# A decoder layer on one core: the features' stage written straight, and the ternary weights moved into the cross attention

## The chip, the core and the metric

The kernel runs on one core of a Trainium2 chip. Its engines are TensorE (matrix products and turnings into PSUM), VectorE, ScalarE and GpSimd (element work) and SyncE, whose queue here issues the transfers between HBM and SBUF. Each runs its own list of instructions in order, and they wait for each other on semaphores. The metric is the device time of one execution in microseconds.

## What is computed

x is [2, 2048, 512], 16 heads, three sublayers, each followed by a residual and a layer norm:

```python
paths = sigmoid(x @ Wp + bp)                     # 16 heads x 5 levels
agree = pq * pk + (1 - pq) * (1 - pk)
sim = cumprod(agree, -1).sum(-1) / 5             # causal
x = layernorm(x + (softmax(sim) @ V) @ Wo)
x = layernorm(x + cross_attention(x, ctx, ctx, mask, ...))   # 77 context rows
# bitlinear: rows of x rounded to 8 bits, weights to -1, 0, 1:
scale = 1.0 / clip(mean(abs(w)), 1e-05)
wq = clip(round(w * scale), -1.0, 1.0) / scale
x = layernorm(x + bitlinear(silu(bitlinear(x, w_gate)) * bitlinear(x, w_up), w_down))
```

w_gate and w_up are [2048, 512], w_down is [512, 2048].

## The kernel before

The stages follow each other as blocks; at the end of each all engines meet.

1. **Constants**, then **cross_keys_values**: the context is turned, its keys and values are made. Its SyncE part also issues the first loads of the next stage (w_vz, the weights of values and paths, and the first chunk of each batch).
2. **features_and_values**: eight chunks of 512 rows, the two batches alternating. For each tile of 128 rows TensorE turns x (L390) and projects it with w_vz (L400); ScalarE and VectorE drain it; after four tiles VectorE makes 32 features per head from a tanh (L610 to L620), TensorE turns them (L444), ScalarE keeps them as featT, and SyncE stores v and the features to HBM. Between the chunks the three weight matrices of the feed-forward are made ternary, one per pair of chunks: GpSimd loads a whole matrix in 16 transfers (L547), VectorE sums its magnitudes (L569), TensorE totals the sums over partitions, ScalarE scales and rounds (L490), VectorE clamps to a bf16 ternary tile (L587, L588), TensorE turns it in 64 blocks (L414), and ScalarE copies it to ternaryT (L497).
3. **tree_attention**: 8 items (batch, four heads). SyncE loads keyT, queryT and value of an item from HBM in four chunks of seven transfers (L746 to L750); scores, exponentials, weighing.
4. **cross_attention**: 8 units (chunks) of 512 rows. The work is one list of jobs, the course, written by hand in phase(u); each engine walks the whole list and takes its own jobs, so the list sets the order on every engine, SyncE included. Per unit: load (tree_ctxT, four tree_inverse, mask, x_in: L960, L964, L1143, L1145), scale (VectorE multiplies tree_ctxT by tree_inverse, L972), out (four products with Wo, L1168, and a residual), norm1, turn, query (four products, L1202), scores (TensorE L1208, into PSUM banks 0 to 3; VectorE L1347 to L1352), exp (ScalarE), invert (VectorE L1358, L1359, then GpSimd L1280), softT (TensorE turns the probabilities, L1212, again into banks 0 to 3), weigh, out2, norm2, store, cap (the mask, L1365, L1366), bias (GpSimd). The line around which the change turns reads

```python
jobs += [("exp", u, 2), ("invert", u, 2), ("scores", u, 3), ("query", u + 1, 0), ("query", u + 1, 1),
         ("load", u + 2), ("scale", u + 2), ("query", u + 1, 2), ("exp", u, 3), ("softT", u, 2),
         ("invert", u, 3), ("query", u + 1, 3), ("weigh", u, 2), ("cap", u + 2), ("bias", u + 1)]
```

   On SyncE the load of u+2 waits only for the four out jobs of u+1 and the cap of u+1, which is what it overwrites.
5. **feed_forward**: 32 tiles; gate and up products (L1508), down product (L1516), with ternaryT as the moving side, and transposing DMAs (L1468, L1475) for the rounded rows.

Of the kernel before, what the change touches and what calls it, by code (L numbers as in the profile page):

```python
# [5 lines left out]
ACT = mybir.ActivationFunctionType  # L6
# [74 lines left out]
def build(nc, x, ctx, mask, Wp, bp, Wv, Wo, Wq, bq, Wk, bk, Wv2, bv, Wo2, bo, w_gate, w_up, w_down, out):  # L81
# [5 lines left out]
    with ExitStack() as stack:  # L87
# [7 lines left out]
        core.identityb = sb("identityb", [P, P], BF16)  # L95
# [5 lines left out]

        core.ternaryT = sb("ternaryT", [P, 3, INNER * D // P], BF16)
        core.dequant = sb("dequant", [P, 3])
# [13 lines left out]
        constants(nc, core)  # L117
        features_and_values(nc, core, x, Wp, bp, Wv, (ctx, Wk, bk, Wv2, bv), (w_gate, w_up, w_down))
# [15 lines left out]
        tree_attention(nc, core, Wo, Wq, bq, Wo2, bo)  # L134
        core.res = [sb(f"res{b}", [P, NT, D]) for b in range(B)]
        core.x2_stored = stack.enter_context(nc.semaphore("x2_stored"))
        core.x2_tiles = [sb(f"x2_{n}", [P, D]) for n in range(2)]
        core.x2_loaded = [stack.enter_context(nc.semaphore(f"x2_loaded{n}")) for n in range(U)]
        cross_attention(nc, core, x, mask)
# [3 lines left out]
def constants(nc, core):  # L143
    with ExitStack() as stack:
        made = stack.enter_context(nc.semaphore("constants_made"))
        block = stack.enter_context(nc.Block())

# [15 lines left out]
        @block.vector  # L163
        def _(dve):
            dve.wait_ge(made, 8)
            nc.vector.tensor_copy(core.identity16[:], core.identity[:]).then_inc(made, 1)
            nc.vector.tensor_copy(core.identityb[:], core.identity[:]).then_inc(made, 1)
            dve.wait_ge(made, 10)


def cross_keys_values(nc, core, ctx, Wk, bk, Wv2, bv, load_next):

    B, S2 = core.B, core.S2
    keyT, value = core.xkeyT, core.xvalue
    with ExitStack() as stack:
        def sb(name, shape, dt=F32):
            return stack.enter_context(nc.sbuf_tensor(name, shape, dt))

        def sem(name):
            return stack.enter_context(nc.semaphore(name))

        wk = sb("wk", [P, ND, D])
        wv = sb("wv2", [P, ND, D])
        cs = sb("ctx_rows", [S2, B, D])
        cT = sb("ctx_turned", [P, ND, B * S2])
        bk_col = sb("bk_col", [P, ND])
        bv_all = sb("bv_all", [P, D])
        ctx_loaded, k_loaded, v_loaded = sem("kv_ctx_loaded"), sem("k_weights_loaded"), sem("v_weights_loaded")  # L190
        turned, kept = sem("kv_turned"), sem("kv_kept")
        made, done = sem("kv_made"), sem("kv_done")
        block = stack.enter_context(nc.Block())

        @block.sync
        def _(sp):
            sp.dma_start(cs[:], ctx.rearrange("b s d -> s b d")).then_inc(ctx_loaded, 16)
            sp.dma_start(wk[:], Wk.rearrange("(d p) n -> p d n", p=P)).then_inc(k_loaded, 16)
            with nc.allow_non_contiguous_dma(reason="one bias to a partition"):
                sp.dma_start(bk_col[:], bk.rearrange("(m p) -> p m", p=P)).then_inc(k_loaded, 16)  # L200
            sp.dma_start(wv[:], Wv2.rearrange("(d p) n -> p d n", p=P)).then_inc(v_loaded, 16)
            sp.dma_start(bv_all[:], bv.rearrange("(a n) -> a n", a=1).broadcast_to([P, D])).then_inc(v_loaded, 16)
            load_next(sp)

        @block.tensor
        def _(pe):
            pe.wait_ge(ctx_loaded, 16)
            for b in range(B):
                for d in range(ND):
                    last = nc.tensor.transpose(core.psum[:, b, d * S2:(d + 1) * S2], cs[:, b, d * P:(d + 1) * P],  # L210
                                               core.identity[0:S2, 0:S2])
            last.then_inc(turned, 1)
            pe.wait_ge(kept, B)
            pe.wait_ge(k_loaded, 32)
            for m in range(QUADS):
                for d in range(ND):
                    last = nc.tensor.matmul(core.psum[:, 2 + m, 0:B * S2], wk[:, d, m * P:(m + 1) * P], cT[:, d, :],
                                            start=(d == 0), stop=(d == ND - 1))
                last.then_inc(made, 1)
            pe.wait_ge(v_loaded, 32)  # L220
            for b in range(B):
                for d in range(ND):
                    last = nc.tensor.matmul(core.psum[0:S2, 6 + b, :], cT[:, d, b * S2:(b + 1) * S2], wv[:, d, :],
                                            start=(d == 0), stop=(d == ND - 1))
                last.then_inc(made, 1)

        @block.vector
        def _(dve):
            dve.wait_ge(turned, 1)
            for b in range(B):  # L230
                nc.vector.tensor_copy(cT[:, :, b * S2:(b + 1) * S2],
                                      core.psum[:, b, 0:ND * S2].rearrange("p (d s) -> p d s", s=S2)).then_inc(kept, 1)
            dve.wait_ge(k_loaded, 32)
            for m in range(QUADS):
                dve.wait_ge(made, m + 1)
                for j in range(4):
                    for b in range(B):
                        rows = slice(32 * j, 32 * j + 32)
                        nc.vector.tensor_scalar(keyT[b][rows, m, :],
                                                core.psum[rows, 2 + m, b * S2:(b + 1) * S2], bk_col[rows, m:m + 1],  # L240
                                                None, ALU.add).then_inc(done, 1)
            dve.wait_ge(v_loaded, 32)
            for b in range(B):
                dve.wait_ge(made, QUADS + b + 1)
                nc.vector.tensor_tensor(value[b][:], core.psum[0:S2, 6 + b, :], bv_all[0:S2, :],
                                        ALU.add).then_inc(done, 1)


def features_and_values(nc, core, x, Wp, bp, Wv, cross, weights):
# [9 lines left out]
    B, S = core.B, core.S  # L259
    BLOCKS = core.INNER * D // P // P  # L260
    QB = BLOCKS // NT
    STEPS = S // CH
    NZ = H * DEPTH
    HALF = (D + NZ) // 2
    with ExitStack() as stack:
# [9 lines left out]
        xs = [sb(f"xs{b}", [P, NT, D]) for b in range(B)]  # L275
        w_loaded = sem("vz_weights_loaded")
        x_loaded = [sem(f"x_loaded{b}") for b in range(B)]

        def load_x(sp, b, i):
            sp.dma_start(xs[b][:], x[b].rearrange("(i t p) d -> i p t d", t=NT, p=P)[i]).then_inc(x_loaded[b], 16)  # L280

        def first_loads(sp):
            sp.dma_start(w_vz[:, :, 0:D], Wv.rearrange("(d p) n -> p d n", p=P)).then_inc(w_loaded, 16)
            sp.dma_start(w_vz[:, :, D:D + NZ], Wp.rearrange("(d p) n -> p d n", p=P)).then_inc(w_loaded, 16)
            sp.dma_start(bp_all[:], bp.rearrange("(a n) -> a n", a=1).broadcast_to([P, NZ])).then_inc(w_loaded, 16)
            for b in range(B):
                load_x(sp, b, 0)
# [1416 lines left out]
```

## Time and profile before

| | us |
|---|---|
| median of 3 runs | 1709.02 (1707.23 to 1712.35) |
| the profiled execution, its own time | 1709.75 |
| its span | 1707.9 |
| context keys and values, first loads | 0 to 26 |
| features and values | 26 to 234 |
| waiting for item 0 | 234 to 248 |
| tree attention | 248 to 842 |
| cross attention | 842 to 1345 |
| feed-forward, from its first product | 1358 to 1708 |

The profile is one execution. Times are from the span's start. A row of the timeline gives start, duration, engine and line, and in brackets the idle time of the engine before it and what ended it. Line numbers are those of the kernel before.

### The profile page before, as it was taken

To read this page: it belongs to the slowest core of one execution; us is meant where nothing else is said; L and a number is where in the kernel's file an instruction comes from. 1 tells how busy PE (TensorE), PEld (TensorE's weight loads), DVE (VectorE), ACT (ScalarE), POOL (GpSimd) and SP (SyncE) were. 2 spreads that over 40 slices of the span, in tenths; PEclk is the share of its full clock that TensorE was granted. 3 is DMA by queue.
4 is the path that set the end of the run, shared out by engine and by line. 5 is a ranking of instruction groups with operands and counts; after the bars stand their busy time and mean duration, and the time that the engine had idled before them with its cause. 6 is when DMAs were issued, how large, how long until landed. Compare 5 with 4: busy or idle time off the path is not lost. (4 is left out here: it accounts for less than half of the span.)

```text
span 1707.9 us, 39315 instructions
## 1 busy us (share of the span) xinstructions
PE 1575.5 (92%) x16254; PEld 845.5 (50%) x16254; DVE 1370.1 (80%) x1556; ACT 973.5 (57%) x1166; POOL 301.0 (18%) x324
## 2 busy tenths in 40 slices
PE   7988849999999999999879999999999699999997
PEld 5766624444444444444335555555555344444443
DVE  2876538999999999999747778778777499999995
ACT  1555538999999999999413333323323345555442
POOL 3113000000000000000012132133222123344444
PEclk9999969999999999999889999999998899999999
DMA  7466465516334254442122302321300255444443
GB/s 244 151 182 204 123 154 144 110 46 138 77 85 107 54 133 109 109 96 65 37 79 79 103 26 78 103 65 49 93 26 1 81 96 118 111 111 116 113 111 81
DMA packets 213371, 171.00 MB, mean 100 GB/s; under 512 B 100043, under 2 KB 173771, under 8 KB 213221
## 3 DMA queue, kind: packets, MB, share of 16 engines
q1 hardware_dynamic: 209381, 156.23, 35.5%
q0 software_dynamic: 3840, 12.59, 2.5%
q8 instruction: 117, 1.92, 0.5%
q14 instruction: 33, 0.27, 0.1%
HBM read 105.33 MB, written 42.47 MB: 87 GB/s over the span
## 5 line engine op out<-in xcount | busy, mean ns | idle before, releaser
L871 ACT ACTIVATE probs<-psum 128x1024 f32<-128x1024 f32 (+3 forms) x640 | 532.3, 914 | 55.9 <-PE psum L809 31.5
L914 DVE TENSOR_TENSOR sums<-sums,probs 128x2048 f32<-128x2048 f32 (+2 forms) x224 | 414.6, 1851 | 20.3 <-ACT probs L871 1.1
L805 PE MATMUL psum<-queryT,keyT 128*32 128x512 f16 (+3 forms) x5120 | 339.6, 349 | 24.9 <-DMA value<-v_d 15.1
L821 PE MATMUL psum<-probs,value 128*32 128x512 f32 (+3 forms) x2560 | 297.3, 529 | 17.4 <-ACT numer L877 15.2
L805 PEld LDWEIGHTS psum<-queryT,keyT 128*32 128x32 f16 x5120 | 151.3, 97 | 221.6 <-issue 103.8
L1508 PE MATMUL psum<-ternaryT,xqT 128*128 128x512 bf16 x1024 | 227.7, 381 | 15.2 <-DMA xqT<-xq 12.3
L1539 ACT ACTIVATE hid<-psum,undo 128x512 f32<-128x512 f32 x128 | 87.4, 684 | 156.6 <-PE psum L1508 156.6
L1508 PEld LDWEIGHTS psum<-ternaryT,xqT 128*128 128x128 bf16 x1024 | 100.3, 98 | 138.2 <-DMA xqT<-xq 13.2
L1266 POOL TENSOR_TENSOR rstd<-moments,eps 128x4 f32<-128x4 f32 x16 | 3.2, 198 | 822.7 <-DVE moments L1324 822.7
L400 PE MATMUL psum<-w_vz,xT 128*128 128x296 f32 x512 | 134.0, 415 | 6.0 <-ACT xT L478 6.0
L914 DVE TENSOR_TENSOR sums<-probs 128x2048 f32<-128x2048 f32 (+1 forms) x48 | 105.7, 2202 | 24.2 <-ACT probs L871 24.1
L1168 PE MATMUL psum<-xw_o,cT 128*128 128x512 f32 x256 | 121.8, 620 | 0.7 <-ACT cT L1248 0.7
L1516 PE MATMUL psum<-ternaryT,hqT 128*128 128x512 bf16 x512 | 117.4, 383 | 4.3 <-DMA hqT<-hq 4.3
L1168 PE MATMUL psum<-xw_o,tree_ctxT 128*128 128x512 f32 x256 | 117.5, 610 | 2.3 <-PEq L660 2.3
L1202 PE MATMUL psum<-resT,xw_q 128*128 128x512 f32 x256 | 115.6, 606 | 0.7 <-ACT resT L1241 0.7
L1280 POOL TENSOR_TENSOR soft<-soft,inv 128x1232 f32<-128x1232 f32 x32 | 72.7, 2273 | 244.8 <-DVE inv L1359 244.8
L400 PEld LDWEIGHTS psum<-w_vz,xT 128*128 128x128 f32 x512 | 94.9, 190 | 34.5 <-ACT xT L478 7.9
L809 PE MATMUL psum<-identity,causal 128*32 128x128 f16 x2048 | 110.1, 220 | 0.8 <-issue 0.8
L821 PEld LDWEIGHTS psum<-probs,value 128*32 128x32 f32 x2560 | 78.4, 110 | 62.3 <-ACT probs L871 21.9
L1633 DVE SCALAR_TENSOR_TENSOR hid<-psum,undo,hid 128x512 f32<-128x512 f32 x128 | 95.5, 746 | 15.3 <-PE psum L1508 11.9
L1246 ACT ACTIVATE softT<-psum 77x2048 f32<-77x2048 f32 x32 | 59.8, 1868 | 82.9 <-PE psum L1212 82.8
L1234 ACT ACTIVATE soft<-soft 128x1232 f32<-128x1232 f32 x32 | 39.3, 1228 | 98.4 <-DVE soft L1352 98.4
(117 smaller groups left out, 2030.6 us busy)
## 6 DMA issues: line engine op xcount, KB each, us to landing
keyT<-feat_d SPq DMA_DIRECT2D x128, 128.0 KB, 3.0
queryT<-feat_d SPq DMA_DIRECT2D x64, 256.0 KB, 4.7
xs<-in_x SPq DMA_DIRECT2D x8, 1024.0 KB, 6.2
v_d<-vs SPq DMA_DIRECT2D x32, 256.0 KB, 6.2
feat_d<-featT SPq DMA_DIRECT2D x8, 1024.0 KB, 4.4
value<-v_d SPq DMA_DIRECT2D x32, 256.0 KB, 5.9
ctxT_d<-numer SPq DMA_DIRECT2D x32, 256.0 KB
tree_ctxT<-ctxT_d SPq DMA_DIRECT2D x8, 1024.0 KB, 5.7
```

What stands on the lines that cost most here:

```text
L400: last = nc.tensor.matmul(bank[VZ[t % 2][half]][:, 0:HALF], xT[b][:, t, d, :], w_vz[:, d, half * HALF:(half + 1) * HALF], start=(d == 0), ...
L805: last = nc.tensor.matmul(to[k:k + 32, e, q0:CH], keyT[:, kt // NT, h, keys:keys + 32], queryT[:, qc, h, q0:CH], start=True, stop=not diag ...
L809: last = nc.tensor.matmul(to[k:k + 32, e, q0:q0 + P], core.causal[:, k:k + 32], core.identity16[:], start=False, stop=True)
L821: last = nc.tensor.matmul(psum[32 * h:32 * h + 32, NUM, q0:CH], value[:, kt // NT, kt % NT, 32 * h:32 * h + 32], probs[n % RING][:, h, q0:CH],
L871: nc.scalar.activation(probs[n % RING][:, 2 * u:2 * u + 2, q0:CH], places(n, u)[:, :, q0:CH], ACT.Exp, scale=1.0 / DEPTH).then_inc(exped.s ...
L914: nc.vector.tensor_tensor(into[:, :, q0:CH], other[:, :, q0:CH], tile[:, :, q0:CH], ALU.add)\
L1168: last = nc.tensor.matmul(out, of[:, d, t * P:(t + 1) * P], w[:, d, :], start=(d == 0), stop=(d == ND - 1))
L1202: last = nc.tensor.matmul(bank(k), wq[:, d, t * P:(t + 1) * P], xT[:, d, :], start=(d == 0), stop=(d == ND - 1))
L1508: last = nc.tensor.matmul(psum[:, banks[c % len(banks)], :], xqT[n % 2][:, d, :], w[:, d, c * CH:(c + 1) * CH], start=(d == 0), stop=(d == ...
L1516: last = nc.tensor.matmul(psum[:, DOWN[n % 2], :], hqT[n % 2][:, c, :], downT[:, c, :], start=(c == 0), stop=(c == NI - 1))
L1539: nc.scalar.activation(hid[n % 2][:, c * CH:(c + 1) * CH], psum[:, GATE[c % 2], :], ACT.Silu, scale=undo[n % U][:, 0:1]).then_inc(silu_don ...
L1633: nc.vector.scalar_tensor_tensor(out=part, in0=psum[:, UP[c], :], scalar=undo[n % U][:, 1:2], in1=part, op0=ALU.mult, op1=ALU.mult).then_i ...
```

## The change

- The stage of features is written without loops and takes batch 0 first, then batch 1. The first loads (the first tile of x, w_vz, the other three tiles, the bias) are issued within the block of the constants. There is a second featT buffer.
- The context keys and values are made at the end of that stage, under the features of the last chunk; their copies are ScalarE's. Their weights land in the tiles of Wo and Wq of the cross attention.
- keyT, queryT and value are allocated ahead, and item 0's four chunks are loaded while batch 1 is projected (load_item).
- The ternary weights leave this stage. In the cross attention the course gets further jobs: each matrix is fetched twice in 8 parts of 1024 columns, first for the sums, then, after the total, to be rounded (ScalarE) and clamped (VectorE); a transposing DMA of SyncE turns each part into ternaryT, which TensorE and ScalarE did. There are two natural buffers and one ternary buffer. The 49 groups of jobs are spread behind the jobs query, bias and norm1, about six to a unit.
- Four x2 tiles of the feed-forward lie in tree_inverse.

```diff
-        constants(nc, core)
-        features_and_values(nc, core, x, Wp, bp, Wv, (ctx, Wk, bk, Wv2, bv), (w_gate, w_up, w_down))
...
+            features_and_values(nc, core, x, Wp, bp, Wv, ctx, Wk, bk, Wv2, bv)
+            tree_attention(nc, core, Wo, Wq, bq, Wo2, bo)
...
+        core.x2_tiles = [core.tree_inv[:, n, :] for n in range(NT)]
...
+        def first_loads(sp):
+            for t in range(NT):
+                sp.dma_start(xs[0][:, t], rows_of(0)[:, t]).then_inc(tile_loaded[t], 16)
+                if t == 0:
+                    sp.dma_start(w_vz[:, :, 0:D], Wv.rearrange("(d p) n -> p d n", p=P)).then_inc(w_loaded, 16)
...
+            load_x(1)
+            load_kv()
+            for k in range(CHUNKS):
+                if k + 2 < CHUNKS:
+                    sp.wait_ge(x_turned, NT * (k + 1))
+                    load_x(k + 2)
+                if k:
+                    store_features(k - 1)
+                store_v(k)
+                if k >= PER_BATCH:
+                    c = k - PER_BATCH
+                    stored_chunks(core, sp, c)
+                    load_item(core, sp, 0, c)
+            store_features(CHUNKS - 1)
...
+            for g in range(TILES):
+                k, t = divmod(g, NT)
+                if g + 1 < TILES:
+                    turn(g + 1)
+                project(g)
+                if k and t == 2:
+                    turn_features(k - 1, (0, 1))
+                elif k and t == 3:
+                    turn_features(k - 1, (2, 3))
+            context_keys()
+            context_values()
+            turn_features(CHUNKS - 1, range(NT))
...
+        def weight_jobs():
+            fetches = [("fetch", n, s, again) for n in range(len(weights)) for again in range(2) for s in range(PARTS)]
+            yield fetches[:2]
+            for r, (_, n, s, again) in enumerate(fetches):
+                jobs = [("ternary" if again else "sum", n, s)] + fetches[r + 2:r + 3]
+                if (s, again) == (PARTS - 1, 0):
+                    jobs.append(("total", n))
+                if r + 1 < len(fetches) and fetches[r + 1][3]:
+                    jobs.append(("round",) + fetches[r + 1][1:3])
+                yield jobs
...
+        SPOTS = ("query", "bias", "norm1")
...
+                elif kind == "fetch":
+                    n, s, again = job[1:]
+                    if again:
+                        if s >= 2:
+                            ternary_made.wait(sp, k, ("ternary", n, s - 2))
+                        else:
+                            summed.wait(sp, k, ("sum", n, PARTS - 2 + s))
+                    elif s >= 2:
+                        summed.wait(sp, k, ("sum", n, s - 2))
...
+                elif kind == "ternary":
+                    n, s = job[1:]
+                    ternary_made.wait(sp, k, job)
+                    first = s * BLOCKS * P
+                    sp.dma_start_transpose(core.ternaryT[:, n, first:first + BLOCKS * P].rearrange(
+                        "p (c r) -> p c r", r=P), ternary[:]).then_inc(ternary_turned.sem, 16)
...
+                elif kind == "round":
+                    n, s = job[1:]
+                    natural_loaded[s % 2].wait(act, k, ("fetch", n, s, 1))
+                    weight_scaled.wait(act, k, ("total", n))
...
+                if kind == "sum":
+                    n, s = job[1:]
+                    natural_loaded[s % 2].wait(dve, k, ("fetch", n, s, 0))
...
+                if kind == "ternary":
+                    n, s = job[1:]
+                    rounded.wait(dve, k, ("round", n, s))
+                    if (n, s) != (0, 0):
+                        ternary_turned.wait(dve, k - 1, ("ternary",))
```

On SyncE's queue in the cross attention, before, the loads of two successive units stand like this (mask_in and x_in end a load, x_d is the store of a unit, the names in brackets are the semaphores waited for):

```order
L960 DMA tree_ctxT<-ctxT_d 128x4x512 [waits inverse_stored,cap_made,x_kept_by_dve]
L964 DMA tree_inverse<-inverse_d 32x4x512 x4
L1143 DMA mask_in<-in_mask_BxSxS_ik 128x4x77
L1145 DMA x_in<-in_x 128x4x512
L1155 DMA x_d<-res 128x4x512 [waits ln_normed]
L960 DMA tree_ctxT<-ctxT_d 128x4x512 [waits inverse_stored,cap_made,x_kept_by_dve]
```

On the same queue after the change, from the store of unit 0 to the load of unit 3:

```order
L1101 DMA x_d<-res 128x4x512 [waits ln_normed]
L1090 DMA_TRANSPOSE ternaryT<-ternary 128x8x128 [waits ternary_made]
L1083 DMA natural<-in_L_ffn_w_gate 128x8x128 [waits ternary_made]
L1090 DMA_TRANSPOSE ternaryT<-ternary 128x8x128 [waits ternary_made]
L1083 DMA natural<-in_L_ffn_w_gate 128x8x128 [waits ternary_made]
L1090 DMA_TRANSPOSE ternaryT<-ternary 128x8x128 [waits ternary_made]
L1083 DMA natural<-in_L_ffn_w_gate 128x8x128 [waits ternary_made]
L834 DMA tree_ctxT<-ctxT_d 128x4x512 [waits inverse_stored,cap_made,x_kept_by_dve]
L838 DMA tree_inverse<-inverse_d 32x4x512 x4
```

Three turnings, each behind a wait for VectorE, now stand between the store and the load.

On VectorE before, from the scores of part 3 (psum to soft) over the scaling of tree_ctxT, the sums of the softmax (total) and the cap to the scores of the next unit:

```order
L1352 TENSOR_TENSOR soft<-soft,top 128x1232 [waits x_dve_chain]
L972 TENSOR_TENSOR tree_ctxT<-tree_ctxT,tree_inverse 128x2048 [waits tree_inverse_loaded,tree_ctxT_loaded,scores_shifted]
L1358 TENSOR_REDUCE total<-soft 128x16 [waits x_exped]
L1359 RECIPROCAL inv<-total 128x16 [waits x_dve_chain]
L1365 TENSOR_SCALAR cap<-mask_in 128x308 [waits x_chunk_loaded,sums_inverted]
L1366 TENSOR_SCALAR cap<-cap 128x308 [waits x_dve_chain]
L1347 TENSOR_TENSOR soft<-psum,cap 128x1232 [waits x_made,cap_made]
```

And on VectorE after, the same stretch in a unit with ternary parts:

```order
L1289 TENSOR_SCALAR ternary<-natural 128x1024 [waits ternary_turned,natural_rounded,scores_shifted]
L1290 TENSOR_SCALAR ternary<-ternary 128x1024 [waits x_dve_chain]
L1289 TENSOR_SCALAR ternary<-natural 128x1024 [waits ternary_turned,natural_rounded]
L1290 TENSOR_SCALAR ternary<-ternary 128x1024 [waits x_dve_chain]
L846 TENSOR_TENSOR tree_ctxT<-tree_ctxT,tree_inverse 128x2048 [waits tree_inverse_loaded,tree_ctxT_loaded]
L1289 TENSOR_SCALAR ternary<-natural 128x1024 [waits ternary_turned,natural_rounded]
L1290 TENSOR_SCALAR ternary<-ternary 128x1024 [waits x_dve_chain]
L1344 TENSOR_REDUCE total<-soft 128x16 [waits x_exped]
L1345 RECIPROCAL inv<-total 128x16 [waits x_dve_chain]
```

Two ternary parts stand ahead of the scaling and one behind it; two more follow, before and after the cap.

## Rows read from the trace of the kernel before

**Rows 1.** The page: TensorE's busy tenths in 40 slices.
```profile
PE   7988849999999999999879999999999699999997
```

**Rows 2.** Windows: stretch, length, PE, PEld, DVE, ACT, POOL busy, clock, DMA share, GB/s.
```profile
27.00:45.00 18.00, 17.57 (x79) 13.41 (x78) 1.61 (x7) 3.74 (x9) 11.00 (x15) 1.00 0.95 287
...
90.00:215.00 125.00, 108.38 (x710) 84.38 (x711) 86.75 (x112) 72.41 (x92) 16.31 (x20) 1.00 0.54 164
...
900.00:1150.00 250.00, 250.00 (x1811) 141.42 (x1813) 194.58 (x274) 80.88 (x83) 67.92 (x39) 1.00 0.25 75
```

**Rows 3.** Timeline of the start: start, duration, engine, line, operation.
```profile
6.70 1.29 PE L210 MATMUL psum<-identity,ctx_rows 77*128 77x77 f32 x8 [6.70 <-DMA ctx_rows<-in_ctx]
...
10.52 7.01 PE L217 MATMUL psum<-ctx_turned,wk 128*128 128x154 f32 x32 [2.53 <-DMA bk_col<-in_L_xattn_bk]
...
17.37 7.03 PE L223 MATMUL psum<-wv,ctx_turned 128*77 128x512 f32 x16
...
27.85 4.25 PE L400 MATMUL psum<-w_vz,xT 128*128 128x296 f32 x16 [0.43 <-ACT xT L478]
...
31.94 0.60 PE L390 MATMUL psum<-identity,xs 128*128 128x128 f32 x4
...
36.37 0.60 PE L390 MATMUL psum<-identity,xs 128*128 128x128 f32 x4
```

**Rows 4.** Timeline of TensorE at the end of the features' stage.
```profile
218.52 1.06 PE L444 MATMUL psum<-identity,parts 128*128 128x128 f16 x16
...
228.75 1.89 PE L444 MATMUL psum<-identity,parts 128*128 128x128 f16 x16 [9.17 <-DVE parts L620]
...
248.01 0.62 PE L805 MATMUL psum<-queryT,keyT 128*32 128x512 f16 x4 [15.10 <-DMA value<-v_d]
```

**Rows 5.** Windows of TensorE alone: stretch, length, busy, granted clock, DMA share, GB/s.
```profile
248.00:251.00 3.00, 2.99 (x52) 0.50 1.14 217
...
863.30:867.00 3.70, 3.67 (x16) 0.50 0.46 117
```

**Rows 6.** Timelines of the cross attention, SyncE, VectorE and TensorE.
```profile
908.28 0.37 SPq L960 DMA_DIRECT2D tree_ctxT<-ctxT_d  x1
...
967.55 0.37 SPq L960 DMA_DIRECT2D tree_ctxT<-ctxT_d  x1
...
926.62 2.29 DVE L972 TENSOR_TENSOR tree_ctxT<-tree_ctxT,tree_inverse 128x2048 f32<-128x2048 f32 x1
...
930.11 1.44 DVE L1358 TENSOR_REDUCE total<-soft 128x16 f32<-128x1232 f32 x1 [1.20 <-ACT soft L1234]
...
935.63 1.44 DVE L1347 TENSOR_TENSOR soft<-psum,cap 128x1232 f32<-128x1232 f32 x1 [1.15 <-PE psum L1208]
...
938.96 1.91 PE L1212 MATMUL psum<-identity,soft 128*77 128x128 f32 x16
```

**Rows 7.** Groups by line: busy and mean ns, idle before.
```profile
L569 DVE TENSOR_REDUCE row_sums<-natural 128x1 f32<-128x2048 f32 x12 | 27.1, 2277 | 0.0
...
L587 DVE TENSOR_SCALAR ternary<-natural 128x2048 bf16<-128x2048 f32 x12 | 14.9, 1245 | 0.0
...
L588 DVE TENSOR_SCALAR ternary<-ternary 128x2048 bf16<-128x2048 bf16 x12 | 8.6, 716 | 0.4
...
L1366 DVE TENSOR_SCALAR cap<-cap 128x308 f32<-128x308 f32 x8 | 14.1, 1767 | 0.3
```

**Rows 8.** Timelines: a load of the cross attention, its use, and a transposing DMA's issue.
```profile
864.20 0.37 SPq L960 DMA_DIRECT2D tree_ctxT<-ctxT_d  x1
...
875.26 2.29 DVE L972 TENSOR_TENSOR tree_ctxT<-tree_ctxT,tree_inverse 128x2048 f32<-128x2048 f32 x1 [11.53 <-DMA tree_inverse<-inverse_d]
...
1355.21 1.34 SPq L1468 DMA_TRANSPOSE xqT<-xq  x1
```

**Rows 9.** DMA issues: transfer, issuer, count, median us to landing.
```profile
xqT<-xq SPq DMA_TRANSPOSE x32, 2.6
...
hqT<-hq SPq DMA_TRANSPOSE x32, 4.3
```

More of the change, by code:

```diff
@@ L166, in _ @@
             nc.vector.tensor_copy(core.identity16[:], core.identity[:]).then_inc(made, 1)
[L167 to L246, printed above, removed]
@@ L249, in features_and_values, with after @@
[L249 to L262, printed above, removed]
+            dve.wait_ge(made, 9)
+def after(eng, sem, count):
+    if count > 0:
+        eng.wait_ge(sem, count)
+def features_and_values(nc, core, x, Wp, bp, Wv, ctx, Wk, bk, Wv2, bv):
+    B, S, S2 = core.B, core.S, core.S2
+    PER_BATCH = S // CH
+    CHUNKS = B * PER_BATCH
+    TILES = CHUNKS * NT
     NZ = H * DEPTH
@@ L536, in _ @@
[L536 to L549 removed]
+                                         ACT.Copy).then_inc(f_kept, 1)
@@ L610, in main, with products @@
+            def products(k, own):
+                dve.wait_ge(tanh_done, k + 1)
+                after(dve, split, k)
+                s = zs[k % 2][:].rearrange("p t (h m) -> p (t h) m", m=DEPTH)
                 own.link(nc.vector.tensor_copy(prods[:, :, 1:2], s[:, :, 0:1]))
@@ L1085, in cross_attention, with fetch_loads @@
         assert B == 2 and NT == 4 and QUADS == 4
-        course = start() + [job for u in range(UNITS - 2) for job in phase(u)] + close(UNITS - 1)
+        SPOTS = ("query", "bias", "norm1")
+        course = with_weights(start() + [job for u in range(UNITS - 2) for job in phase(u)] + close(UNITS - 1))
+        def fetch_loads(job):
+            return max(1, BLOCKS * P // weights[job[1]].shape[0])
         def kinds(*names, by=1):
@@ L1106, in cross_attention @@
         scaled = Signal(sem("probs_scaled"), kinds("invert"), course)
+        natural_loaded = [Signal(sem(f"natural_loaded{n}"), lambda job, n=n: 16 * fetch_loads(job)
+                                 if job[0] == "fetch" and job[2] % 2 == n else 0, course) for n in range(2)]
+        summed = Signal(sem("natural_summed"), kinds("sum"), course)
+        weight_scaled = Signal(sem("weight_scale_ready"), kinds("total"), course)
+        rounded = Signal(sem("natural_rounded"), kinds("round"), course)
+        ternary_made = Signal(sem("ternary_made"), kinds("ternary"), course)
+        ternary_turned = Signal(sem("ternary_turned"), kinds("ternary", by=16), course)
         dve_chain, pool_chain = sem("x_dve_chain"), sem("x_pool_chain")
@@ L1174, in take @@
                 if kind not in BY_DVE + BY_ACT:
+                    return
+                if kind == "total":
+                    summed.wait(pe, k, ("sum", job[1], PARTS - 1))
+                    wait_free(pe, k)
+                    nc.tensor.matmul(bank(k)[:, 0:PARTS], core.ones[:], row_sums[:],
+                                     start=True, stop=True).then_inc(made.sem, 1)
                     return
@@ L1284, in _ @@
                 take(k, job)
-        LINKS = {"out": 3, "out2": 3, "norm1": NT - 1, "norm2": NT - 1, "scores": 1, "invert": 1, "cap": 1, "scale": 0, "unpack": 0}
+        LINKS = {"out": 3, "out2": 3, "norm1": NT - 1, "norm2": NT - 1, "scores": 1, "invert": 1, "cap": 1, "scale": 0, "unpack": 0, "sum": 0,
+                 "total": 2, "ternary": 1}
         def links(job):
```

550 lines of the change are left out of this document (260 added, 290 removed).

## The prediction

> **What bounds the kernel now.** I read the page's slices first (40 of 42.7 us): TensorE's read 9 nearly everywhere, except in the first six, about the 20th and at the 32nd [rows 1]. So the first question for every stage is whether TensorE waits, and for whom. Second, the windows by stage. The stage of features and values (27 to 234 us) holds work of TensorE nearly throughout (108.38 of 125 us in its middle [rows 2]), and then comes a hole: the first score runs at 248.01 us behind 15.10 us of idleness [rows 4]. The cross attention (900 to 1150 us) has TensorE busy 250.00 of 250.00 us, while VectorE is busy 194.58 of the same 250 [rows 2]. That stage repeats with a period of 59.3 us per chunk (the load of chunk 2 is issued at 908.28, that of chunk 3 at 967.55 [rows 6]). There TensorE is the bound by a thin margin and VectorE has 13 us of air per period, which is not one block but several short waits. The change takes work out of the first stage and puts it on VectorE, ScalarE and the SyncE queue of the third, so these margins decide.
>
> **The features' stage: what goes.** (a) The start. The first projection runs at 27.85 us, behind 14 us of context keys and values on TensorE and their loads [rows 3]. Afterwards the first tile of x and w_vz are issued first, 2.3 MB in all with the bias row and the rest of chunk 0. The kernel's first load is used at 6.70 us now [rows 3] and stands in a block of its own behind the constants; in the constants' block it can land about 2 us earlier, and the 2.0 MB behind it take 7 us at the 287 GB/s of the busiest window [rows 2]. So the first projection starts at about 11 us; bounds 10 and 14. (b) The straight run. One tile costs 4.43 us on TensorE, projection and the next turn (31.94 to 36.37 [rows 3]); 32 of them are 141.8 us. 28 tiles of features at 1.06 us per two [rows 4] are 14.8 us. VectorE, busy 86.75 of 125 us there with the weights' work in it [rows 2], loses that work and does not bind. Last projection: 11 + 157 = 168 us. (c) The context keys, now last: 3 us of turning and copies, 7.01 and 7.03 us of products [rows 3], and then 3.2 us of the last features, whose split ends under them (it made TensorE wait 9.17 us at 228.75 [rows 4]). With 1 us to end the block the scores start at 168 + 21.5 = 189.5 us. They need no load there: the seven transfers of each chunk of item 0 are issued during batch 1's chunks, and the last chunk's only wait for the queue. The hole from the last feature copy to the first score (it waited for the value load [rows 4]) goes with it. The scores start now at 248.0 us: **gain 58.5 us**. The clock adds 1 us, since the first 3 us after that hole ran at a granted clock of 0.50 [rows 5]. Bounds 48 and 62.
>
> **The tree attention** is the same program, its loads for items 1 to 7 are in the same order. Nothing there.
>
> **The cross attention: what is added.** 24 sums over 1024 columns (half of 2277 ns [rows 7], 1.14 us each), 24 pairs of ternary operations (halves of 1245 and 716 ns [rows 7], 1.1 us with the link between them), three totals: 55 us of VectorE. ScalarE's 24 roundings, of half the size of the 12 before, fall where it is busy 80.88 of 250 us [rows 2]: no bound. Six such jobs per period are 6.8 us of VectorE, well below its 13 us of air. If only the share counted, the price would be almost nothing.
>
> The place decides otherwise. **SyncE's queue takes its jobs in order**, and the new fetches and turnings stand ahead of the load of chunk u+2. Before, that load was issued at 908.28 us, as soon as the last out product was kept, and VectorE used it at 926.62 without a wait: 18 us of cover [rows 6]. Now the queue first waits for the weight job at the first query and for that at the second, and the latter is the last thing VectorE does before it wants the load. So the whole round trip is exposed. The trace has it once: issued at 864.20, used at 875.26, VectorE idle before it 11.53 us [rows 8]. **Load wait, per period:** 11.1 us, plus the issue of a fetch ahead of it (0.5) and 0.5 MB of it on the same queues at 287 GB/s (1.8 us): 13.4 us. In a period with ternary parts a transposing DMA is issued too (1.3 us [rows 8]): 14.7 us.
>
> **Waits for the turned buffer.** There is one ternary buffer; the next pair waits for the transposing DMA of the one before. xqT (512 columns) lands in 2.6 us, hqT (2048 columns) in 4.3 us [rows 9]; for 1024 columns I take 3.3, nearer to the smaller. In a period of five ternary parts it is 3.3 us at the second query, 1.6 after the inversion, 0.7 behind the cap: 5.6 us.
>
> **What is late next.** VectorE is 1.20 us idle for the exponentials and 1.15 us idle for the scores [rows 6], and TensorE has 1.9 us between the freed banks (937.07) and its softT at 938.96 [rows 6]. Together 4.2 us are absorbed. The rest holds TensorE at softT of part 3, since it needs both the inverted sums and the banks of the next scores. A period of sums costs 6.8 + 13.4 + 1 (fetch issued late) - 4.2 = 17.0 us, one of ternary parts 6.8 + 14.7 + 5.6 - 4.2 = 22.9 us. The six periods by their jobs: 20 (sums, then ternary), 24, 18 (sums, total), 23, 21 (sums, but two ternary parts at norm1), 20: **126 us**. Each hold is 15 to 20 us of idle TensorE, behind which the clock is low. After the idle 5.7 us before 863.3 the granted clock was 0.50 (1.2 GHz) for the 3.7 us shown, after the hole before 248 for 3 us [rows 5]; that is 1.5 to 2 us lost each time, **10 us** in all. The Trainium skill (TensorE: Matmul & The Clock Gate, HAM oscillation) says the same of kernels whose products wait for a transfer in every turn of a loop, that the return to full clock is paid each time; the two stretches above agree, and the terms here are theirs. **Start and close:** the sums at the first bias wait for a fetch (3 us); in the close four ternary parts stand ahead of the last inversion of chunk 6, two of them waiting for a fetch (8 us). Cross attention: **+147 us**. The bounds: the bare 11.1 us of load and one turning wait of 2.6 us give 13.7 us in a period of sums and 16.3 in one of ternary parts, some +88 in all without a loss of clock, start or close. At the other end a turning costs 4.3 us, and GpSimd holds back VectorE's ternary operations as it seems to hold the cap's second one, of the same form (1767 ns in the mean for 308 columns, where a whole 2048-column ternary operation took 1245 [rows 7]): +190.
>
> The Trainium skill (Advanced Engine Details and Errata, DMA Advanced Topics) states that on TRN2 transposing DMAs are as fast as regular ones. By this the turning wait would be that of a small load, 2.1 to 3.0 us, and the sum about 5 us less; the rows of xqT and hqT are of that size, and no term uses the rule.
>
> **The feed-forward** is unchanged; two more x2 tiles live elsewhere.
>
> **Sum.** 1707.9 - 59 + 147 = 1796 us of span, 1.85 us around it as before, 1798; the profiled run (1709.75) is 0.7 us above the median, so **1797 us**, +5.2%.
>
> **Rivals.** (1) *The load stays covered:* if SyncE reached it early enough, or VectorE's air took the wait, a period would cost at most the added 6.8 + 5.6 - 4.2 = 8 us in ternary periods and 3 in the others, some 30 us in all: 1709 - 59 + 30 = 1680 us, faster. For it: 13 us of air, TensorE never idle in 250 us. Against: the order, where the two weight jobs stand between the load and what released it. It decides at a wait of about 4 us before the scale. (2) *A milder wait:* less than the bare 11.1 us stays exposed; with the low bound and the low gain, 1709 - 50 + 88 = 1747 us, and down to 1712 if half is covered. (3) *Worse:* ScalarE is in order too, and a rounding whose fetch was issued at the last ternary part holds back copies that free TensorE's banks; with GpSimd's hold, +190 against a gain of 48: 1850 us. (4) *The first stage gains little,* because the loads of x or the stores of v hold it: 20 us less gain, 1817 us.
>
> **Chances.** Forecast with its bounds (1745 to 1850) 0.70, (4) is within it; milder (1712 to 1745) 0.10; worse than 1850 0.10; no change 0.03; faster 0.07. The range 1735 to 1855 leaves out under 2 in 10. Faster by over 0.3% (about what a measurement can tell here) 0.07, within it 0.03, slower 0.90.
>
> **What would show it.** Right: first projection near 11 us, scores from about 190 us, no 14 us hole; in the cross attention VectorE idle 10 us or more before six of the eight scalings of tree_ctxT, released by the tree_inverse load; TensorE idle before softT, at a period of 76 to 83 us, granted clock at 0.50 behind it. Wrong: scalings without a wait and a period near 60 us; or waits of ScalarE's rounding as long as VectorE's, which would put the cause on the fetches.

## The result and the profile after

| | before | after |
|---|---|---|
| median, us | 1708.12 (1706.96 to 1712.35, 4 runs) | 1832.26 (1830.17 to 1833.67, 4 runs) |
| ratio | 1 | 1.072, 95% interval 1.0701 to 1.074 |
| span of the profiled execution | 1707.9 | 1829.2 |
| first score of the tree attention | 248.0 | 186.6 |
| first product of the cross attention | 842.0 | 779.1 |
| first product of the feed-forward | 1357.8 | 1479.3 |

The change makes the kernel 7.2% slower. It gains 62.9 us up to the cross attention and loses 184.4 us within it (700.2 us from its first product to the feed-forward's, 515.8 before). The rest is as it was. The page of the kernel after shows both: TensorE's slices, and its granted clock, in tenths.

```profile
PE   7999899999999999888594958695866969999997
...
PEclk9999999999999999989797979797988989999999
```

A slice is 45.7 us. Up to the 16th nothing is left of the hole of [rows 4]. From the 20th to the 33rd nearly every second slice is low, and the clock falls with it.

**The first stage.** TensorE's timeline at the start and the end of the features' stage:

```profile
12.04 5.31 PE L321 MATMUL psum<-w_vz,xT 128*128 128x296 f32 x16
...
161.65 4.21 PE L321 MATMUL psum<-w_vz,xT 128*128 128x296 f32 x16
...
169.53 4.44 PE L352 MATMUL psum<-ctx_turned,xw_o 128*128 128x154 f32 x32 [2.24 <-ACT ctx_turned L414]
173.81 7.03 PE L362 MATMUL psum<-xw_q,ctx_turned 128*77 128x512 f32 x16
...
186.55 0.62 PE L679 MATMUL psum<-queryT,keyT 128*32 128x512 f16 x4 [2.61 <-ACTq L42]
```

The projections run from 12.04 to 165.86 us without a gap worth naming, the context's keys and values follow, and the score starts 2.61 us after the last turning instead of 15.10.

**The cross attention.** What answers to [rows 6] is one unit of the kernel after, first SyncE (start, duration of the issue):

```profile
956.39 1.24 SPq L1090 DMA_TRANSPOSE ternaryT<-ternary  x1
957.67 0.58 SPq L1083 DMA_DIRECT2D natural<-in_L_ffn_w_gate  x1
960.95 1.24 SPq L1090 DMA_TRANSPOSE ternaryT<-ternary  x1
962.24 0.57 SPq L1083 DMA_DIRECT2D natural<-in_L_ffn_w_gate  x1
962.93 0.58 SPq L834 DMA_DIRECT2D tree_ctxT<-ctxT_d  x1
```

then VectorE:

```profile
959.77 0.69 DVE L1289 TENSOR_SCALAR ternary<-natural 128x1024 bf16<-128x1024 f32 x1 [3.41 <-DMA ternaryT<-ternary]
960.50 0.43 DVE L1290 TENSOR_SCALAR ternary<-ternary 128x1024 bf16<-128x1024 bf16 x1
975.25 2.29 DVE L846 TENSOR_TENSOR tree_ctxT<-tree_ctxT,tree_inverse 128x2048 f32<-128x2048 f32 x1 [14.33 <-DMA tree_inverse<-inverse_d]
977.46 0.69 DVE L1289 TENSOR_SCALAR ternary<-natural 128x1024 bf16<-128x1024 f32 x1
978.18 0.43 DVE L1290 TENSOR_SCALAR ternary<-ternary 128x1024 bf16<-128x1024 bf16 x1
982.04 0.69 DVE L1289 TENSOR_SCALAR ternary<-natural 128x1024 bf16<-128x1024 f32 x1 [3.43 <-DMA ternaryT<-ternary]
...
987.36 4.49 DVE L1352 TENSOR_SCALAR cap<-cap 128x308 f32<-128x308 f32 x1
```

and TensorE and ScalarE:

```profile
970.61 1.94 PE L1170 MATMUL psum<-softT,xvalue 77*32 77x128 f32 x32 [8.94 <-ACT softT L1205]
...
994.60 3.31 PE L1165 MATMUL psum<-identity,soft 128*77 128x128 f32 x16 [15.26 <-DVE soft L1333]
...
961.94 1.15 ACT L1193 ACTIVATE natural<-natural,scale 128x1024 f32<-128x1024 f32 x1 [8.16 <-DMA natural<-in_L_ffn_w_gate]
```

The second ternary pair ends at 960.93, its turning is issued at 960.95, the fetch at 962.24, the load only at 962.93. VectorE has wanted the load's data since 960.93: 14.33 us idle. Two turned-buffer waits of 3.4 us flank it. The 994.60 row is where TensorE pays: it turns the probabilities through banks that VectorE frees late. The cap's 4.49 us stand in that chain too; it took 2.25 at most before. A second hold, at 970.61, came by ScalarE: two roundings waited 8.16 and 2.87 us for their fetches, with the eviction of the probabilities queued behind them. The waits of the whole stage, VectorE, TensorE and ScalarE (us in total, times, longest):

```profile
DVE tree_ctxT L846 <- DMA tree_inverse<-inverse_d: 103.9, 7, 17.2
DVE ternary L1289 <- DMA ternaryT<-ternary: 37.0, 13, 3.4
...
PE psum L1165 <- DVE soft L1333: 82.1, 5, 20.2
PE psum L1126 <- DVE row_sums L1271: 31.4, 3, 22.3
PE psum L1170 <- ACT softT L1205: 17.7, 2, 8.9
...
ACT natural L1193 <- DMA natural<-in_L_ffn_w_down: 39.2, 5, 11.7
...
ACT natural L1193 <- DMA natural<-in_L_ffn_w_gate: 35.9, 5, 11.1
ACT natural L1193 <- DMA natural<-in_L_ffn_w_up: 31.3, 4, 12.9
ACT natural L1193 <- DVE scale L1282: 23.0, 1, 23.0
```

The PE row at L1126 is the total of a matrix: TensorE sits at a small product over the eight columns of sums until VectorE has made the last one, and all its later products (scores at the longest of these waits, queries at the other two) queue behind it.

Windows of TensorE alone over five periods, from the load of unit 2 to that of unit 7 (length, busy, clock), first before, then after:

```profile
908.28:1204.62 296.34, 296.34 (x2163) 1.00 0.25 75
```

```profile
872.32:1309.73 437.41, 320.29 (x2166) 0.86 0.37 99
```

The same products take 24.0 us more of busy time, since part of them runs at the low level of the clock, and 117.1 us are idle. The low clock stands behind each hold, as in [rows 5]:

```profile
905.00:908.00 3.00, 2.87 (x14) 0.50 0.93 218
994.00:997.00 3.00, 2.40 (x12) 0.50 0.58 175
```

0.50 is 1.2 of 2.4 GHz, and the 15.46 and 15.26 us ahead of these stretches were idle. The Trainium skill (TensorE: Matmul & The Clock Gate, HAM oscillation) describes this state of a loop that starves its products in every turn; the two rows agree.

### The profile page after: what moved, and what is told of

Its sections match the earlier page's. It is cut to its first block and busy times, and to the rows that moved or that the text cites. A ratio compares the mean times of both kernels' runs of the same rounds, so it can differ in the third digit from the quotient of the medians.

```text
span 1829.2 us, 38553 instructions
## 1 busy us (share of the span) xinstructions
PE 1581.7 (86%) x16033; PEld 850.3 (46%) x16062; DVE 1381.7 (76%) x1557; ACT 958.0 (52%) x1164; POOL 262.4 (14%) x276
## 5 line engine op out<-in xcount | busy, mean ns | idle before, releaser
L788 DVE TENSOR_TENSOR sums<-sums,probs 128x2048 f32<-128x2048 f32 (+2 forms) x224 | 414.5, 1851 | 20.8 <-ACT probs L745 0.9
L679 PE MATMUL psum<-queryT,keyT 128*32 128x512 f16 (+3 forms) x5120 | 339.2, 349 | 12.4 <-ACT probs L745 9.4
L679 PEld LDWEIGHTS psum<-queryT,keyT 128*32 128x32 f16 x5120 | 151.0, 97 | 210.0 <-issue 106.4
L1165 PE MATMUL psum<-identity,soft 128*77 128x128 f32 x512 | 69.7, 295 | 82.1 <-DVE soft L1333 82.1
L1155 PE MATMUL psum<-resT,xw_q 128*128 128x512 f32 x256 | 122.7, 635 | 0.7 <-ACT resT L1200 0.7
L1115 PE MATMUL psum<-xw_o,tree_ctxT 128*128 128x512 f32 x256 | 117.1, 608 | 2.3 <-PEq L548 2.3
L1165 PEld LDWEIGHTS psum<-identity,soft 128*77 128x77 f32 x512 | 65.5, 163 | 99.6 <-issue 99.6
L1619 DVE SCALAR_TENSOR_TENSOR hid<-psum,undo,hid 128x512 f32<-128x512 f32 x128 | 95.5, 746 | 15.1 <-PE psum L1494 11.5
```

The lines of the kernel that those rows point to most:

```text
L679: last = nc.tensor.matmul(to[k:k + 32, e, q0:CH], keyT[:, kt // NT, h, keys:keys + 32], queryT[:, qc, h, q0:CH], start=True, stop=not diag ...
L788: nc.vector.tensor_tensor(into[:, :, q0:CH], other[:, :, q0:CH], tile[:, :, q0:CH], ALU.add)\
L1115: last = nc.tensor.matmul(out, of[:, d, t * P:(t + 1) * P], w[:, d, :], start=(d == 0), stop=(d == ND - 1))
L1155: last = nc.tensor.matmul(bank(k), wq[:, d, t * P:(t + 1) * P], xT[:, d, :], start=(d == 0), stop=(d == ND - 1))
L1165: last = nc.tensor.transpose(psum[0:S2, h // 4, (h % 4) * P:(h % 4 + 1) * P], soft[t][:, h, :], core.identity[:])
L1619: nc.vector.scalar_tensor_tensor(out=part, in0=psum[:, UP[c], :], scalar=undo[n % U][:, 1:2], in1=part, op0=ALU.mult, op1=ALU.mult).then_i ...
```

## The experiments

All are timed beside the kernel before, whose median was 1709.9 in the first set (e0 to e3), 1710.4 in the second (e4 to e6) and 1709.3 in the last (e7); beside the kernel after it was 1708.1. A period is the mean of five, from the issue of the load of unit 2 to that of unit 7. The diffs are shortened to the entries that matter.

| kernel | median, us | ratio to before, 95% | period, us |
|---|---|---|---|
| before | 1709.9 | 1 | 59.3 |
| e0, before with a late load | 1775.27 | 1.0364 to 1.0398 | 70.6 |
| after | 1832.26 | 1.0701 to 1.074 | 87.5 |
| e4, after, item 0 loaded late | 1845.51 | 1.0768 to 1.0804 | 87.3 |
| e1, after, load issued early | 1757.63 | 1.0253 to 1.0287 | 75.0 |
| e2, e1 and two ternary buffers | 1738.21 | 1.0144 to 1.0178 | 72.2 |
| e5, e2 with the weights' steps spread | 1705.08 | 0.9958 to 0.9978 | 68.7 |
| e6, e5 with later roundings | 1709.21 | 0.9964 to 0.9997 | 67.9 |
| e7, e5 with no step behind a period's load | 1671.72 | 0.9759 to 0.9792 | 61.7 |
| e3, after without the weights' work | 1647.53 | 0.9615 to 0.9647 | 59.3 |

**e0: the load's cover alone, in the kernel before.**

```diff
+                        if u >= 2:
+                            shifted.wait(sp, k, ("scores", u - 2, 3))
```

> The kernel before, with one wait added: from unit 2 on, SyncE issues the load of a unit only after VectorE's scores of part 3 two units earlier, which is where the weight jobs release it in the changed kernel; no weight work is added. Theory (the exposed round trip of the load is the main cost of the change): each of six scalings of tree_ctxT waits about 11 us, TensorE absorbs some 4 us of it, the rest comes with 1 to 2 us of low clock: 8 to 9 us per period, 45 to 70 us in all, near 1762 us. Rival (VectorE's 13 us of air take the wait, and the cost of the change is the added work itself): less than 10 us, at most 1718 us.

It cost 65.4 us. VectorE's waits for the load over the stage (us in total, times, longest; the first of the seven, 11.4 us at the start, was there before the edit too):

```profile
DVE tree_ctxT L972 <- DMA tree_inverse<-inverse_d: 79.7, 7, 12.3
```

and one of them in its timeline:

```profile
937.09 2.29 DVE L972 TENSOR_TENSOR tree_ctxT<-tree_ctxT,tree_inverse 128x2048 f32<-128x2048 f32 x1 [11.34 <-DMA tree_inverse<-inverse_d]
```

The kernel before, in which TensorE was busy for the whole period, loses 11.3 us per period to a queue order alone. VectorE's 13 us of air took almost none of the new waits, 11.4 us each in the mean. The likely reason, read from [rows 6] and not tried by itself, is that this air is not in one block and not behind the scaling.

**e1: the load back behind the product that frees its buffers.**

```diff
-("out", u + 1, 3), ("norm1", u + 1),
+("out", u + 1, 3), ("load", u + 2), ("norm1", u + 1),
...
-                     ("load", u + 2), ("scale", u + 2), ("query", u + 1, 2), ("exp", u, 3), ("softT", u, 2),
+                     ("scale", u + 2), ("query", u + 1, 2), ("exp", u, 3), ("softT", u, 2),
```

> The changed kernel with one job moved: the load of unit u+2 stands directly behind the last out job of unit u+1, ahead of the weight job at norm1, as it was released before. All weight work stays. Theory: the waits before the scalings (103.9 us in seven) all but the first vanish, the waits of the ternary parts for their turned buffer and for a late fetch stay: 16 to 19 us less in a period of ternary parts, 14 in one of sums, some 95 us in all, near 1737 us (1725 to 1755). Rival (VectorE's share, ScalarE's waits for fetches, or the transposing DMAs set the period): less than 30 us of gain, above 1800 us.

It gave 74.6 us, 12.4 for each of the six loads that moved. That is under the 95 that I had put on it, and 1757.63 lies 3 us outside my range of 1725 to 1755, but it is far from the rival's figure. Of VectorE's seven waits for the load one is left, at the start, whose load did not move. TensorE's waits of the stage:

```profile
PE psum L1170 <- ACT softT L1205: 18.7, 4, 8.9
PE psum L1126 <- DVE row_sums L1271: 18.2, 3, 9.1
PE psum L1165 <- DVE soft L1333: 15.0, 5, 4.4
```

The 82.1 us at L1165 are 15.0 now. ScalarE's waits for fetches fell with them, from 106.4 us to 67.4 (25.3, 23.6 and 18.5 for the three matrices), though no fetch was moved in the list. A loss of 48 us against before is left, although the first stage gains over 60.

**e2: a second ternary buffer**, on top of e1, with a semaphore for each.

```diff
-        ternary = sb("ternary", [P, BLOCKS * P], BF16)
+        ternary = [sb(f"ternary{n}", [P, BLOCKS * P], BF16) for n in range(2)]
```

> The kernel with the early load, and two ternary buffers instead of one, so that a pair of ternary operations waits for the turning two parts back. Theory: the 37.0 us that VectorE waits for turned buffers vanish, but the fetch for a part is still issued only when the part two back is made, so the last part of a period is late anyway: 5 to 20 us less than the kernel with the early load alone. Rival (the transposing DMAs are what holds the ternary periods): 25 us less or more.

19.4 us, at the upper end of what I expected of it.

**e3: the rest of the change.** The sums, roundings, ternary operations, fetches and turnings are left out, and the ternary weights are zeros.

> The changed kernel without the weights' work: nothing is fetched, summed, rounded or turned; GpSimd fills ternaryT with zeros and dequant with ones, three short fills behind each bias job. It leaves out the ternary weights, and its time is that of the first stage's gain alone. Theory (the first stage gains 61 to 63 us, the whole loss is the weights' place in the cross attention): cross attention as before, 516 us, 1646 us in all (1640 to 1655). Rival (something else in the cross attention got slower, such as the moved buffers): well above 1660 us.

1647.5 us, with the period of the kernel before. So the first stage is worth 62 us by itself, and the weights' work in the cross attention costs 185.

**e4: the early load of item 0.**

```diff
-                    stored_chunks(core, sp, c)
-                    load_item(core, sp, 0, c)
...
+            for c in range(QC):
+                stored_chunks(core, sp, c)
+                load_item(core, sp, 0, c)
```

> The changed kernel with the loads of tree attention's item 0 moved out of the features' stage, to the start of tree attention's own queue on SyncE, as before. Two views. (a) The early load is a term of its own: the wait of 15.10 us at the end of the old features' stage comes back, less the 2.61 us that is left now, so +12 us (8 to 14), near 1844 us. (b) The context keys, which now stand last on TensorE (166.6 to 180.8 us), hide the load anyway, since SyncE is through with the batch-0 stores long before: within 4 us of the changed kernel, 1829 to 1836 us. I hold (b) for somewhat likelier, as the load would be issued near 168 us and need about 15.

View (a) holds, not the one I favoured: +13.3 us. TensorE's timeline, the first score of the tree attention:

```profile
200.88 0.62 PE L680 MATMUL psum<-queryT,keyT 128*32 128x512 f16 x4 [13.98 <-DMA value<-v_d]
```

The context keys hide nothing of it. All engines meet between the two stages: the first of the 28 transfers is issued at 189.47 us, behind TensorE's last turning at 186.28, although they read only batch 0, whose features had long been stored. I had left that meeting out.

**e5: the steps of the weights spread**, on top of e2. One step (a sum or a ternary part with its fetch and rounding) stands at each of six places of a period; more are in the start and the close, and the load of unit 1 is issued earlier.

```diff
-        SPOTS = ("query", "bias", "norm1")
...
-                    jobs.append(("total", n))
+                    yield jobs
+                    jobs = [("total", n)]
...
+("softT", u - 1, 3), SPOT, ("invert", u, 0),
+("out2", u - 1, 3), SPOT, ("norm2", u - 1),
+("load", u + 2), SPOT, ("norm1", u + 1),
+("out2", u, 0), SPOT, ("scores", u, 2),
+("exp", u, 2), SPOT, ("invert", u, 2),
+("softT", u, 2), SPOT, ("invert", u, 3),
```

> The changed kernel with the context load directly behind the last product of the unit before, two ternary buffers, the first load of unit 1 earlier, and the steps of the weights (one sum or one ternary part each) no longer bunched behind the queries, bias and norm, but one at each of six places of a period that VectorE idles at in the version without weights (1.2 to 1.5 us each) and at which GpSimd does not multiply; TensorE's total stands one place behind its last sum. Against e2 (1738 us), which has the same work bunched. Theory: what is left of the loss there (91 us over the 1648 us without weights) is bunching: roundings that hold ScalarE while they wait for their part (64 us in sum, behind which softmax evictions stand), 18 us at totals, and ternary operations held by GpSimd. Then this gives 1665 to 1690 us. Rival: the loss is the VectorE work itself (some 55 us of sums and roundings) and the DMA traffic, whatever the place: then over 1715 us.

33.1 us less than e2, and 0.3% under the kernel before, but 15 us short of what I expected: between the two theories. About half of it lies in the five periods (17.5 us), half behind the last load (160.2 us from there to the feed-forward's first product, for 176.6). The edit changed several things at once: TensorE's waits at totals (18.2 us in e2) are gone, and so are GpSimd's holds on VectorE, of which more below. SyncE's queue shows what is left:

```profile
914.44 0.83 SPq L1063 DMA_DIRECT2D mask_in<-in_mask_BxSxS_ik  x1
915.30 1.24 SPq L1065 DMA_DIRECT2D x_in<-in_x  x1
916.58 6.65 SPq L1089 DMA_TRANSPOSE ternaryT<-ternary  x1
923.28 0.58 SPq L1082 DMA_DIRECT2D natural<-in_L_ffn_w_gate  x1
```

and ScalarE's and TensorE's timelines what follows from it:

```profile
929.69 1.15 ACT L1193 ACTIVATE natural<-natural,scale 128x1024 f32<-128x1024 f32 x1 [15.89 <-DMA natural<-in_L_ffn_w_gate]
...
931.95 1.09 PE L1151 MATMUL psum<-identity,res 128*128 128x128 f32 x4 [13.10 <-ACT resT L1200]
```

The issue of a transposing DMA, 1.24 us in the median of this run's 24, took 6.65 us behind the 3 MB of a load, and the next fetch could only be issued behind it.

**e6: roundings three jobs later**, on top of e5.

```diff
+                since = since + 1 if late else 0
+                if since == 3:
+                    out, late = out + late, []
```

> e5 with ScalarE's rounding of the next part put three jobs later, so that its fetch has had longer to land. If ScalarE's waits for fetches are what remains of the bunching, 3 to 15 us under e5; if the spread places already leave each fetch its time, within 2 us of e5.

No gain: 4 us above e5 by the medians, with intervals that overlap. A gain of 3 to 15 us is ruled out. ScalarE's longest wait for a fetch fell from 15.9 to 10.9 us, and TensorE's waits for turned residuals behind it from 27.8 to 20.8; why the time shows nothing of this is open. A later reader did not cure a fetch that is issued late.

**e7: no step directly behind a period's load**, on top of e5. At the start the load of unit 1 also moved, behind the reciprocal of the denominators.

```diff
-("out", u + 1, 0), ("out", u + 1, 1),
+("out", u + 1, 0), ("out", u + 1, 1), SPOT,
...
-("load", u + 2), SPOT, ("norm1", u + 1),
-("out2", u, 0), SPOT, ("scores", u, 2),
+("load", u + 2), ("norm1", u + 1),
+("out2", u, 0), ("scores", u, 2),
...
-                     ("scale", u + 2),
+                     SPOT, ("scale", u + 2),
```

> e5 with its two places behind the context load moved: one ahead of the load, one ahead of the scaling, and the start's reciprocal of the denominators ahead of load 1 again. In e5 SyncE issued the transposing DMA of a ternary part right behind the load's DMAs and was held 6.65 and 6.38 us by it instead of 1.24 us, the next fetch was issued only behind that and landed behind the load, so that one rounding waited 15.9 and 15.3 us on ScalarE, with the evictions of the turned residual behind it, and TensorE waited 13.1 us twice. VectorE waited 15.0 us for the denominators at the start. Theory: the load's transfers collide with the parts' transfers, and with no part due in the 11 us after a load those waits go: 22 to 32 us less than e5 (1705 us), 1673 to 1685 us, under the kernel before. Rival: the collision only moves to the next part, as the load's and the parts' bytes stay the same: within 8 us of e5.

33.4 us less than e5, a little more than expected, and **2.2% faster than the kernel before** (1671.72 against 1709.25 us). Its SyncE queue around the load:

```profile
917.86 1.24 SPq L1089 DMA_TRANSPOSE ternaryT<-ternary  x1
919.14 0.58 SPq L1082 DMA_DIRECT2D natural<-in_L_ffn_w_gate  x1
920.19 0.37 SPq L834 DMA_DIRECT2D tree_ctxT<-ctxT_d  x1
...
932.18 1.25 SPq L1089 DMA_TRANSPOSE ternaryT<-ternary  x1
```

and the window from this load to the next (length, then busy PE, PEld, DVE, ACT, POOL, clock):

```profile
920.19:980.52 60.33, 59.51 (x434) 33.76 (x433) 54.02 (x71) 20.32 (x22) 16.10 (x9) 1.00 0.55 139
```

TensorE is the bound again, with VectorE busy 54 of 60 us. The gain is the periods' (61.7 for 68.7 us, 35 over five). The load moved at the start only changed the name of a wait, from 15.0 us for the denominators to 15.2 us for a fetch: from the stage's first product to the load of unit 2 e7 takes 6.3 us longer than e5, and behind the last load 5.7 less.

## Why the prediction was right, and where its sizes were off

The sign and the cause held: 1832 us lies in the range of 1735 to 1855. The median forecast of 1797 was 35 us too low, all of it in the cross attention (184 us for 147). That it came so near is partly luck: the place of the load was put some 21 us too high, the rest of the weights' work some 59 too low (51 forecast, 147 less 96; 110 measured, 184.7 less 74.6). Both shares were measured in the order of the experiments; taken off in another order they could divide otherwise.

- **First projection and straight run: right.** 12.04 us (forecast 11, bounds 10 to 14), end at 165.86 (168), first score at 186.55 (189.5). The gain was 61.5 us, and 62.9 with the tree attention's faster start (forecast 59.5, and 59 in the sum). The fourth rival falls: no load or store held the stage (170.69 of 186 us busy, clock 1.00). e3 confirms 62 us in whole-kernel time, e4 that 13 of them are the early load's.
- **The load's place: right, measured alone.** Seven scalings waited 14.8 us in the mean (forecast 13.4 to 14.7), where six of eight with 10 us or more were named as the sign. The first of the seven, at the start, had waited 11.5 us before the change too. But the price of the place was 12.4 us per unit (e1: 74.6 over six), in the kernel before 11.3 per period (e0), while the forecast gave the load some 96 of its 126 us, 16 per unit (126 less the 30 of its first rival). The first rival, 1680 us with the load covered, falls with that: e1 had the load covered and stood at 1757.63. It undervalued everything but the load.
- **A sign of being wrong that came, and did not decide.** The forecast named waits of ScalarE's rounding as long as VectorE's as the mark of another cause, the fetches. In total they were as long: 106.4 us in 14 waits against VectorE's 103.9 in seven, though single ones were half as long (7.6 against 14.8 in the mean). e1 settles it for the load's share: with only the loads moved, 74.6 us and 39 of ScalarE's 106.4 went. The sign was badly chosen, since ScalarE's fetches are released by VectorE's ternary operations, which stood behind the same wait.
- **Waits for the turned buffer: right in size, 3.4 us each** (forecast 3.3), 37.0 us in 13 waits. The second buffer gave 19.4 us. The forecast's remark that xqT and hqT land in 2.1 to 3.0 us fits only the first; hqT took 4.3 [rows 9]. No term used it.
- **What is late next: the term that was mis-sized.** The forecast let 6.8 us of work per period pass for 6.8 us, less 4.2 absorbed. With the load and the turned buffer out of the way the stage still cost 91 us more than without the weights (e2 less e3). Its placing was nearly three quarters of that: spreading took 33, keeping the parts off the load another 33, and 24 us are left for e7. The second 33 seem to come, in the main, from a hold that the kernel after did not have: there no issue of a turning took over 1.37 us. The long ones came with the early load (5.17 us at most in e1, 5.96 in e2). In the kernel after two mechanisms were not in the sum. ScalarE waited 106.4 us for fetches and 23.0 for a scale, with evictions queued behind (17.7 us of TensorE). That was named in the third rival, with the +190 that the stage came close to. The totals were counted as VectorE's work, but that TensorE would stand at them, 31.4 us, was named nowhere.
- **The clock: right in kind, too small.** 24.0 us over five periods, forecast 10 in all: the holds were longer, and there were more of them than one per period.
- **GpSimd's hold on VectorE: there, and its share open.** It was counted only in the upper bound. The rows of VectorE and GpSimd at one such place:

```profile
893.91 4.94 POOL L1233 TENSOR_TENSOR res<-res,bo_all 128x2048 f32<-128x2048 f32 x1
894.54 4.60 DVE L1290 TENSOR_SCALAR ternary<-ternary 128x1024 bf16<-128x1024 bf16 x1
```

  In sum it added 12.5 us to the 24 second ternary operations (mean 949 ns, unheld 427) and nothing in e5 and e7, where all 24 took 426 to 428 ns. The two operations of the cap, held as well, took 20.6 us in the kernel after, 32.5 in e2, and 16.7 in the kernel before, e5 and e7. Together these operations lost some 16 us more to GpSimd in the kernel after than in the one before, 21.6 more in e2 and none more in e5. It was not tried by itself, so how much of the spreading's 33 us is this stays open, as does the share of the totals in it.
- **Periods:** forecast 76 to 83 us, measured 87.5 in the mean of five. Those five cost 141.1 us more than before; the terms for them were 106, and most of 10 for the clock.

## What to carry to other kernels

When work is put into a stage that is bound by one engine, the spare share of the others is no measure of its price: ask, for each in-order queue that the new jobs pass (SyncE's first), which prefetch now stands behind a wait for the very engine that will need it. The same 24 sums, roundings and ternary pairs cost 185 us bunched behind the queries, the norm and the bias, and 24 us one by one in the idle places, with an early load and a second ternary buffer. Here small transfers that were due soon were better issued well clear of a large one than right behind it (33 us, e5 to e7).

## What the runs showed of the hardware

- The issue of a transposing DMA held SyncE much longer behind large transfers: 1.24 us in the clear, 6.65, 6.38 and 7.38 us directly behind the loads in e5. The next transposing one was slow too, 3.64, 4.34 and 3.96 us. Everything behind it in the queue waits as long. I had priced it at 1.3 us throughout. In e7 it was 1.24 to 1.25 us at the places shown; its longest, 4.02 us, began 6 us after the last issue of a load. What in the queue or the transfers makes it wait, no run shows.
- A `tensor_scalar` of VectorE from SBUF to SBUF waited out a GpSimd operation that had begun before it: 0.43 us became 4.60 us beside the 4.94 us bias, and the cap's 0.32 us became 4.49. A `tensor_reduce` did not. In e5 one began 2 us into a bias of GpSimd and took its usual 1.44 us, ending before it:

```profile
877.82 4.59 POOL L1233 TENSOR_TENSOR res<-res,bo_all 128x2048 f32<-128x2048 f32 x1
879.80 1.44 DVE L1338 TENSOR_REDUCE top<-soft 128x16 f32<-128x1232 f32 x1
```

  The Trainium skill (SBUF — State Buffer, Who interferes with whom) states this: the two engines share a port pair that the first takes for its whole instruction, and `tensor_scalar` can want it where `tensor_reduce` on trn2 never does. The rows agree.
